# A projection by seven products: another order in its first pass, stores by quarter, large differences on VectorE

## The edit

The first pair of the first pass gets lists of its own on ScalarE and VectorE and takes the products in the order 0, 3, 1, 2, 5, 4, 6; the weights b21 are loaded before b12 and b22, and t1 of the first pass is b12 - b11 directly. The differences t1 and b21 - t2 are made by VectorE in every pass instead of GpSimd; GpSimd keeps the sums of the left operands and the normalisation. Ahead of passes 1 and 2, VectorE makes b22 - b12 in the third pair from the end, instead of making it and t2 in the second from the end. Results are stored in four quarters instead of two halves, each as soon as it is clipped, and the last low halves of the output weights come behind the last quarter.

```diff
+    FIRST = (0, 3, 1, 2, 5, 4, 6)
+    LATER = (0, 2, 1, 3, 4, 5, 6)
...
             weights(0, 0, 0, b11, "b11")
+            weights(0, 1, 0, b21, "b21")
             weights(0, 0, 1, b12, "top")
             weights(0, 1, 1, b22, "top")
-            weights(0, 1, 0, b21, "b21")
...
-                    for i in range(2):
-                        sp.wait_ge(s["combined"], 7 * it + (CLIP12, CLIP21)[i])
-                        sp.dma_start(qkv[2 * q + i, :, (p - 1) * D:p * D].rearrange("p (a n) -> p a n", a=2),
-                                     res[:, 2 * i:2 * i + 2, :]).then_inc(stored[i], 16)
+                    for i, clipped in ((0, CLIP11), (3, CLIP22), (1, CLIP12), (2, CLIP21)):
+                        sp.wait_ge(s["combined"], 7 * it + clipped)
+                        sp.dma_start(qkv[2 * q + i // 2, :, (p - 1) * D + i % 2 * N:(p - 1) * D + (i % 2 + 1) * N],
+                                     res[:, i, :]).then_inc(stored[min(i, 2)], 16)
...
         def _(pool):
-            def part(p, j, one):
...
-                nc.gpsimd.tensor_tensor(r_raw[j][:, :, :], one[:, :, :], t2[:, :, :], ALU.subtract).then_inc(
-                    s["t14_done"], 1)
...
             for it in range(-1, ALL - 1):
                 n = it + 1
-                if (p := first_of(it)) is not None:
-                    part(p, 6, b21)
-                if (p := opens(it)) is not None:
-                    part(p, 1, b22)
...
         def _(act):
+            right_high(0, 0)
+            raw(0)
+            raw(1)
+            left_high(0, 0)
+            right_high(0, 3)
+            left_high(0, 3)
+            right_high(0, 1)
+            left_high(0, 1)
+            left_high(0, 2)
+            right_high(0, 2)
+            right_high(0, 5)
+            left_high(0, 5)
+            snap(0, U1, chain[0], res[:, 0, :], 0)
+            snap(0, V, bank_b, res[:, 4, :], 1)
+            snap(0, U2, chain[0], res[:, 1, :], 2)
+            right_high(0, 4)
+            left_high(0, 4)
+            left_high(0, 6)
+            right_high(0, 6)
+            snap(0, U3, chain[0], res[:, 3, :], 4)
+            raw(2)
+            raw(3)
+            for j in range(6):
+                left_high(1, j)
+            for it in range(1, ALL):
...
         def _(dve):
+            def part(p, j):
+                if p:
+                    dve.wait_ge(s["mm_done"], 7 * (PAIRS * p - 1) + j + 1)
+                if p or j == 6:
+                    dve.wait_ge(s["t_done"], differed(p, 2))
+                    one, other = (b22 if j == 1 else b21), t2
+                else:
+                    one, other = b12, b11
...
+                nc.vector.tensor_tensor(r_raw[j][:, :, :], one[:, :, :], other[:, :, :], ALU.subtract).then_inc(
+                    s["t_done"], 1)
...
             statistics(0)
             statistics(1)
+            right_low(0, 0)
+            left_low(0, 0)
+            right_low(0, 3)
+            left_low(0, 3)
+            part(0, 1)
+            right_low(0, 1)
+            left_low(0, 1)
+            differences(0)
+            left_low(0, 2)
+            right_low(0, 2)
+            right_low(0, 5)
+            left_low(0, 5)
+            right_low(0, 4)
+            left_low(0, 4)
+            left_low(0, 6)
+            part(0, 6)
+            statistics(2)
+            statistics(3)
+            right_low(0, 6)
+            left_low(1, 0)
+            left_low(1, 1)
+            c11(0)
+            c22(0)
+            c12(0)
+            for j in range(2, 6):
+                left_low(1, j)
+            statistics(4)
+            statistics(5)
+            c21(0)
+            for it in range(1, ALL):
+                n, go_on = it + 1, it + 1 < ALL
                 first, opened = first_of(it), opens(it)
+                left_low(it, 6)
                 if first is not None:
+                    part(first, 6)
                     right_low(first, 5)
+                    right_low(first, 6)
                 if opened is not None and opened < PASSES:
+                    sum_for(opened)
                     right_low(opened, 0)
+                    part(opened, 1)
                 if go_on:
                     left_low(n, 0)
                     if opened is not None:
                         right_low(opened, 2)
                         right_low(opened, 1)
                     left_low(n, 1)
+                c11(it)
                 if opened == PASSES:
                     output_low(0)
+                if go_on and opened is None:
                     left_low(n, 2)
+                c22(it)
+                if opened is not None:
+                    c12(it)
+                if go_on and opened is not None:
+                    left_low(n, 2)
                     left_low(n, 3)
+                    right_low(opened, 3)
                     left_low(n, 4)
+                    right_low(opened, 4)
                     left_low(n, 5)
+                if go_on and opened is None:
+                    left_low(n, 3)
+                    left_low(n, 4)
+                    c12(it)
+                    if it + 2 < PAIRS:
+                        statistics(2 * it + 4)
+                        statistics(2 * it + 5)
+                    left_low(n, 5)
+                if it % PAIRS == PAIRS - 3 and it // PAIRS + 1 < PASSES:
                     differences(it // PAIRS + 1)
+                c21(it)
+            output_low(1)
```

More of the change, by code:

```diff
@@ L134, in qkv_phase @@
     bank_b, bank_c = acc[:, 2, :], acc[:, 3, :]
-    names = ("moments normed turned raw_done xt_out t_done t14_done r_hi r_lo summed l_hi l_lo mm_done snapped combined").split()
+    names = ("moments normed turned raw_done xt_out t_done r_hi r_lo summed l_hi l_lo mm_done snapped combined").split()
     s = {n: sem("q_" + n) for n in names}
@@ L140, in qkv_phase @@
     w_in = {n: sem("q_w_in_" + n) for n in ("b11", "top", "b21")}
-    stored = [sem(f"q_stored{i}") for i in range(2)]
+    stored = [sem(f"q_stored{i}") for i in range(3)]
     quarter = sums[:, :, :].rearrange("p a (k c) -> p a k c", k=HK)
@@ L149, in qkv_phase @@
     right = [b11, r_raw[1], t2, b21, b12, b22, r_raw[6]]
-    R_ORDER = (0, 2, 1, 3, 4, 5, 6)
+    FIRST = (0, 3, 1, 2, 5, 4, 6)
+    LATER = (0, 2, 1, 3, 4, 5, 6)
     C11, CLIP11, C22, CLIP22, C12, CLIP12, CLIP21 = range(1, 8)
@@ L155, in formed, with nth, differed @@
     def formed(p, j):
-        return 7 * p + R_ORDER.index(j) + 1
+        return 7 * p + (LATER if p else FIRST).index(j) + 1
+    def nth(it, j):
+        return 7 * it + (j if it else FIRST.index(j)) + 1
+    def differed(p, j):
+        return 4 * p + ({4: 1, 2: 2, 1: 3, 6: 4} if p else {1: 1, 4: 2, 2: 3, 6: 4})[j]
     def row(t):
@@ L174, in weights_ready @@
             eng.wait_ge(w_in["b21"], 16 * (p + 1))
[L175 to L178, removed]
+        if j in (1, 2, 4, 6):
+            eng.wait_ge(s["t_done"], differed(p, j))
     def left_ready(eng, n, j):
@@ L214, in _ @@
                     if it < 0:
-                        sp.wait_ge(s["t_done"], 2)
+                        sp.wait_ge(s["t_done"], differed(0, 2))
                         sp.wait_ge(s["r_lo"], formed(0, 0))
@@ L226, in _ @@
                         sp.wait_ge(s["r_lo"], 7 * p)
-                        sp.wait_ge(s["t14_done"], 2 * p)
+                        sp.wait_ge(s["t_done"], 4 * p)
                         weights(p, 0, 1, b12, "top")
@@ L235, in _ @@
                         weights(p, 0, 0, b11, "b11")
-                    for i in range(2):
-                        sp.wait_ge(s["combined"], 7 * it + (CLIP12, CLIP21)[i])
-                        sp.dma_start(qkv[2 * q + i, :, (p - 1) * D:p * D].rearrange("p (a n) -> p a n", a=2),
-                                     res[:, 2 * i:2 * i + 2, :]).then_inc(stored[i], 16)
-            for i in range(2):
-                sp.wait_ge(stored[i], ALL * 16)
+                    for i, clipped in ((0, CLIP11), (3, CLIP22), (1, CLIP12), (2, CLIP21)):
+                        sp.wait_ge(s["combined"], 7 * it + clipped)
+                        sp.dma_start(qkv[2 * q + i // 2, :, (p - 1) * D + i % 2 * N:(p - 1) * D + (i % 2 + 1) * N],
+                                     res[:, i, :]).then_inc(stored[min(i, 2)], 16)
+            for i in range(3):
+                sp.wait_ge(stored[i], ALL * (32 if i == 2 else 16))
         @block.gpsimd
@@ L250, in normalise @@
                 nc.gpsimd.tensor_scalar(row(t), row(t), m[:, 2:3], m[:, 4:5], ALU.add, ALU.mult).then_inc(s["normed"], 1)
-            def part(p, j, one):
[L254 to L257, removed]
-                nc.gpsimd.tensor_tensor(r_raw[j][:, :, :], one[:, :, :], t2[:, :, :], ALU.subtract).then_inc(
-                    s["t14_done"], 1)
             def add(n, i, to, one, other, op):
                 if n:
-                    pool.wait_ge(s["l_lo"], 7 * (n - 1) + (2, 3, 5, 6)[i])
+                    pool.wait_ge(s["l_lo"], nth(n - 1, (1, 2, 4, 5)[i]))
```

(114 more changed lines are left out.)

## The computation

```python
def _layernorm(x, axis=-1, eps=1e-05):
    m = jnp.mean(x, axis=axis, keepdims=True)
    v = jnp.var(x, axis=axis, keepdims=True)
    return (x - m) / jnp.sqrt(v + eps)
...
    qkv = jnp.einsum('bsd,ed->bse', hidden_states, Wqkv)   # hidden_states = _layernorm(x)
    qkv = jnp.clip(qkv, -CLIP_QKV, CLIP_QKV)               # CLIP_QKV = 8.0
...
x = x + _L0_attn_ref(_layernorm(x, axis=-1), ...)
x = x + _L0_xattn_ref(_layernorm(x, axis=-1), ...)
x = x + _L0_ffn_ref(_layernorm(x, axis=-1), ...)
```

## Baseline

| what | value |
| --- | --- |
| time, median of three runs | 3135.51 us |
| profiled execution, its time and span | 3136.8 us, 3135.0 us |
| TensorE matmul busy | 2898.9 us, 92% |
| VectorE, ScalarE, GpSimd busy | 68%, 45%, 44% |
| mean granted clock of TensorE | 0.974 |
| TensorE busy and clock, 0 to 20 us | 3.79 us, 1.00 |
| 20 to 40 us | 10.03 us, 0.80 |
| 40 to 60 us | 14.97 us, 0.78 |
| 220 to 240 us (second pass opens) | 12.00 us, 0.67 |
| 260 to 280 us (middle of a pass) | 20.00 us, 1.00 |
| 330 to 420 us (third pass opens) | 78.17 us, 0.94 |

### One profiled run, no edit

How to read it: one execution, slowest core, us unless ns; L and a number is a source line. 1 busy time by engine, 2 the same in 40 slices (tenths; PEclk the granted TensorE clock), 3 DMA queues, 4 the chain that set the end, 5 groups by cost and what they waited for, 6 DMA issues and landing times. The chain is left out here.

```text
span 3135.0 us, 41256 instructions
## 1 busy us (share of the span) xinstructions
PE 2898.9 (92%) x14168; PEld 2203.8 (70%) x14168; DVE 2136.4 (68%) x3318; ACT 1426.4 (45%) x3203; POOL 1393.6 (44%) x1133
## 2 busy tenths in 40 slices
PE   5989989599999999999999779999999999799999
PEld 4768878366666666666666468888778888687787
DVE  6676665566666666666666676776766667688887
ACT  4343433456666666666666343333433333233332
POOL 5443432233333443333333434444243333778885
PEclk8999999899999999999999889999999999899999
DMA  3424332111111111111111213333522233733323
GB/s 141 181 108 155 115 148 108 68 48 48 47 47 47 47 47 59 48 47 47 54 47 47 104 61 126 115 114 114 175 88 88 88 115 108 226 104 107 106 81 128
DMA packets 100096, 293.75 MB, mean 94 GB/s; under 512 B 11649, under 2 KB 17793, under 8 KB 95361
## 3 DMA queue, kind: packets, MB, share of 16 engines
q1 hardware_dynamic: 99968, 292.09, 27.7%
HBM read 206.07 MB, written 85.98 MB: 93 GB/s over the span
## 5 line engine op out<-in xcount | busy, mean ns | idle before, releaser
L2070 PE MATMUL ff_room<-xy,ring 128*128 128x512 f32 x1860 | 445.3, 391 | 7.9 <-PEq L1134 7.9
L2070 PEld LDWEIGHTS ff_room<-xy,ring 128*128 128x128 f32 x1860 | 350.8, 189 | 81.2 <-issue 8.2
L2070 PE MATMUL ff_room<-xz,ring 128*128 128x512 f32 x1512 | 366.9, 392 | 12.8 <-ACT ends L1787 7.3
L2137 PE MATMUL ff_room<-w_hi,ring 128*128 128x512 f32 x1232 | 342.5, 395 | 23.2 <-DVE acc L1961 18.4
L2070 PEld LDWEIGHTS ff_room<-xz,ring 128*128 128x128 f32 x1512 | 286.0, 189 | 73.9 <-DVE ring L1471 9.7
L2137 PEld LDWEIGHTS ff_room<-w_hi,ring 128*128 128x128 f32 x1232 | 232.6, 190 | 77.8 <-issue 15.1
L1961 DVE TENSOR_TENSOR acc<-ff_room,acc 128x512 f32<-128x512 f32 x336 | 219.3, 685 | 64.6 <-PE ff_room L2137 63.9
L927 ACT ACTIVATE scores<-scores,neg_max 128x128 f32<-128x128 f32 x512 | 199.0, 390 | 106.8 <-DVE neg_max L708 104.9
L1787 ACT ACTIVATE ends<-ff_room 128x512 f32<-128x512 f32 x126 | 75.3, 598 | 378.2 <-PE ff_room L2070 378.2
L978 POOL TENSOR_TENSOR scores<-scores,row_rec 128x512 f32<-128x512 f32 x128 | 133.1, 1039 | 255.9 <-DVE row_rec L1050 255.9
L1907 DVE TENSOR_TENSOR ends<-ends,ff_room 128x512 f32<-128x512 f32 x168 | 115.2, 686 | 180.5 <-ACT ends L1787 167.3
(11 more groups left out here) (217 smaller groups left out, 6597.0 us busy)
## 6 DMA issues: line engine op xcount, KB each, us to landing
words<-in_w SPq DMA_DIRECT2D x86, 512.0 KB, 5.1
qkv<-qres SPq DMA_DIRECT2D x48, 512.0 KB, 2.7
hid<-ends SPq DMA_DIRECT2D x88, 256.0 KB, 3.3
hraw<-hid SPq DMA_DIRECT2D x20, 1024.0 KB, 5.2
qw<-in_w_attn SPq DMA_DIRECT2D x16, 1024.0 KB, 7.9
qx_raw<-xt SPq DMA_DIRECT2D x16, 1024.0 KB, 5.6
qk_in<-qkv SPq DMA_DIRECT2D x16, 1024.0 KB, 4.9
words<-in_w SPq DMA_DIRECT2D x88, 128.0 KB, 2.9
```

The costliest lines, as they stand in the source:

```text
L2070: last = nc.tensor.matmul(out.rearrange("p (a b) -> p a b", a=SETS), l, r, start=not onto and n == 0, stop=n == len(pairs) - 1, skip_group ...
L2137: last = nc.tensor.matmul(bank2(m, j, pair), l, r, start=onto is None and n == 0, stop=n == len(pairs) - 1, skip_group_check=onto is not None)
```

## A guess before measuring

The prediction took TensorE's products to bound the stage, with time lost at pass openings and in the first pair. Gains of 11, 8, 3 and 4 us sum to 26 us, giving 3109 us, range 3091 to 3123.

## Measured

Run time went down by 0.65%.

The new kernel takes 3115.53 us (median of four runs, 3113.3 to 3118.32); before took 3135.66 us beside it. The ratio is 0.9935, interval 0.9918 to 0.9953: some 20 us faster. The profiled execution took 3113.3 us, its span is 3111.5 us.

A forecast was written before the change was run, and what follows sets the result against it.

The forecast's parts named there:

- The openings of passes 1 and 2: Where passes 1 and 2 open: large differences off GpSimd and the new order gain 11 us at the first, 8 at the second.
- The predicted 9 us for the next rows: At the openings: with one difference made a pair ahead instead of two, next rows can be asked for some 9 us earlier.
- each pays back more than it adds: Large differences moved to VectorE: each takes 2.28 us there without a neighbour, less than it saves by leaving GpSimd.
- the prediction's way to a slower kernel: VectorE, with every large difference and slowed by GpSimd's sums, delays each opening 5 us more: 3145 us; slower: 0.02.
- The new wait for U2 behind a high half: At the openings: copy U2 sits behind the high half of a difference VectorE makes late, so not all is gained; unsized.
- the other reason that the prediction gave: At the openings: VectorE's run stays about 25 us against 19 of TensorE, so not all is gained.
- The first pair: First pair: products 0 and 3 start earlier, though the last product's difference and the statistics come late; 3 us gained.
- The stores by quarter and the last low halves: Stores by quarter and the last low halves moved behind the last result: some 4 us gained.
- In the middle of passes they run almost without a gap: Mid-pass, TensorE's products bound the stage almost without a gap; time is lost at pass openings and in the first pair.

## Looking back

### Why the prediction was right in its time and wrong in two terms

The prediction was 3109 us, range 3091 to 3123; the measured 3115.53 us lie in it. Its 26 us were made of four terms. An opening is here the stretch of three pairs around the start of a new pass.

**The openings of passes 1 and 2, predicted 11 and 8 us: 10.6 and 6.5 us measured, and the main cause of the outcome.** Two differences of 128 x 2048 elements, t1 and b21 - t2, went from GpSimd to VectorE, and VectorE's list was changed there: one difference a pair earlier, and C12, the quarter of the result for which product 1 of the next pair waits, ahead of the late low halves. With all else as in the new kernel, the differences put back on GpSimd made the two openings 6.3 us longer; a sum of 0.68 us on VectorE took 5.00 beside GpSimd's 4.70, and TensorE waited 6.54 us for C12 behind it. In the kernel before, the differences moved alone made the openings 10.7 us shorter, and C12 then waited behind low halves in the old order, TensorE 5.95 us for it. Together they gave 17.1 us. So the move and the order are each shown, but their gains do not add: 10.7 us of the move alone and 10.8 of the order alone make 21.5. At the first opening TensorE waited 8.0 us for C12 before, 7.9 with the order alone, 6.0 with the move alone and 0.7 with both; for copies of ScalarE it waited 5.0, 0.7, 1.6 and 4.6. With the first pair or the stores put back as before the openings stayed at 130.7 and 130.2 us (130.4 in the new kernel), so those parts of the change do not bear on them. Within the order, the difference made earlier and the earlier C12 were not tried apart. The predicted 9 us for the next rows came too: they are asked for 2.2 us into the last pair of the pass instead of 11.0.

The step "each pays back more than it adds" held: VectorE pays 2.28 us for a difference and is spared a stall of some 4 us (4.82 us for a low half of 0.69, 4.46 for a clip of 0.43 in the kernel before). VectorE was still slowed by GpSimd's sums, as the prediction's way to a slower kernel had it (low halves of 128 x 2048 take 3.39 us beside them instead of 2.28), but the openings became shorter all the same.

The Trainium skill, SBUF — State Buffer, section "SBUF: two separate sides", says that VectorE and GpSimd share one pair of ports under an exclusive lock, so that a VectorE operation with two inputs in SBUF, coming second, blocks for the whole GpSimd operation. The trace agrees: 5.00 us for C22, whose two inputs lie in SBUF, from 0.25 us after GpSimd's start to 0.55 us after its end.

**The new wait for U2 behind a high half.** U2 is a copy by ScalarE out of an accumulator bank; the wait for it came as predicted, 4.64 us an opening. It was not what bounds the rest: with U2 moved ahead of that high half an opening fell by only 1.3 us, since TensorE then waited, among others, for a low half of VectorE. VectorE's list being longer than TensorE's work, the other reason that the prediction gave, is by this the stronger of the two.

**The first pair, predicted 3 us: wrong, a loss of 4.0 us.** The step was that products 0 and 3, started earlier, are worth more than the late difference and statistics cost. Product 0 did start 3.8 us earlier and the last product of the pair 4.8 (57.08 us against 61.92), but the second pair starts only 0.7 us earlier and the third 3.97 later than before; in the three other traces with the same lists the third starts 6.2 to 8.0 us later. With the first pair as before in the otherwise new kernel, the third pair starts 6.69 us earlier than in the new one and the time is 3109.28 us, ratio 0.9908 (0.9891 to 0.9924) against 0.9935 (0.9918 to 0.9953) for the whole change.

What the step priced too low is what stands late in the new list, the statistics for the normalisation above all, and the slower matmuls after the breaks. The statistics of the second pair's rows come at 51.15 us instead of 37.48, because the new list of VectorE has them behind four low halves that used to follow them and behind the difference b21 - t2, which used to be GpSimd's. The rows are also loaded later, at 33.80 us instead of 19.30, since their buffer is that of weights which t2 must read first; but they had landed by 40.2 us, and VectorE goes from b21 - t2 to the statistics without idle time, so it is the place in the list that holds them and not the load. The second pair then lasts 27.8 us instead of 23.2. Most of the loss up to the third pair is not idle time, which grows by 0.7 us, but the same 216 matmuls taking 58.1 us instead of 54.8: in the second pair the granted clock of TensorE is 0.88 instead of 1.00, and after 2.88 us idle four matmuls take 2.07 us. When the results of the first pair were put ahead in VectorE's list, the second pair still lasted 27.0 us, and the wait went to rows normalised late. The statistics ahead of b21 - t2 were not tried, so their share in the loss is argued from the trace.

**The stores by quarter and the last low halves, predicted 4 us: 2.8 us, and not by the stores.** With stores by half in the new kernel, the next stage's first load goes out 5.4 us after the last product as with quarters, against 8.4 before, and the ratio is 0.9932 (0.9916 to 0.9949). What is left to give it is VectorE's list at the end, with the last low halves behind the last result; this was not undone alone.

**Not predicted: 5.5 us in pairs 2 to 6.** "In the middle of passes they run almost without a gap" missed a small wait at every pair of the first pass. VectorE took the statistics of the next rows ahead of C12; in the kernel before, five pairs wait some 0.5 us each for C12, and about as much again is lost where the products start anew (the first four matmuls take 1.19 us instead of 1.07). The gain stays with stores by half, with the first pair as before and with the differences on GpSimd (104.30 us each), and is absent where only the differences moved (109.95); what is left as its cause is C12 ahead of the statistics, which was not undone alone.

So the terms in the traces make 17.1 - 4.0 + 2.8 + 5.5 = 21.4 us against the 26 of the sum. That the time lies in the range is in part luck: the first pair missed by 7 us, and the 5.5 us of the middle, which no term held, make up for most of it.

### What to carry to other kernels

An operation that is off the path on one engine may sit on it through a neighbour: price it by what the neighbour's short operations take beside it, not by its own length. When two changes shorten the same stretch, try each alone, since their gains need not add: when one wait goes, the next one comes to light. An earlier first product is worth nothing if the same reorder puts the preparation of the work behind it late in an engine's list; look not only at when its data land, but at when that engine comes to them.

### What the hardware showed beyond that

GpSimd is slowed too: a sum of the left operands takes 1.27 us where it comes first (at 14.23 us in the new kernel) and 3.34 beside VectorE's large operations. The start varies between kernels that have the same lists there: in four traces with the new lists of the first pair the third pair starts at 91.78 to 95.86 us, with 33.7 to 35.7 us of idle time of TensorE up to there and 58.1 to 60.5 for the same 216 matmuls, so both the waits and the clock vary (mean granted clock over the first 90 us 0.85 to 0.89). After an idle stretch groups of four matmuls take 2.07 us, the 1.2 GHz level, instead of 1.07.
